# A transformer layer on one core: first statistics on VectorE, the attention division on GpSimd, the last eight heads' reciprocals spread inside the chip

## The chip, the cores and the metric

The kernel runs on one core of one Trainium2 chip. The time is device microseconds of that core for one execution; the median of three runs is 2064.39 us (2062.08 to 2064.6). The core has TensorE (PE, with its weight loads as PEld), VectorE (DVE), ScalarE (ACT), GpSimd (POOL), and SyncE (SP), which here only issues DMAs.

## The reference

One pre-norm layer for 32 batches of 512 tokens and 256 channels, 16 heads of 16 channels, all in float32:

```python
def layer(x):                                   # x: 32 x 512 x 256
    x = x + attention(layernorm(x))
    return x + ffn(layernorm(x))

def attention(x):
    q, k, v = split(x @ qkv_w.T)                # 16 heads of 16
    q, k = rotary(q), rotary(k)
    s = q @ k.T * 16 ** -0.5 + min(pos_k - pos_q, 0) * slope[h] * 8.0
    return concat(softmax(s) @ v) @ proj_w.T + proj_b

def ffn(x):
    return x @ W.T + b + (x @ V_r) @ C.T        # rank 32 correction
```

## The kernel before

Five programs, one for each engine, are written out by hand and meet only at semaphores. All of them walk over the same slots, `for slot in range(FIRST_SLOT, END_SLOT)`, from -21 to 523; slot 16 b + h is the slot of head h of batch b. A table at the top of the file gives each step its slot (or its half slot) relative to a batch: `QK`, `V`, `PROJ`, `FFN`, `XT`, `X2T` are half slots of matmuls, `DIVIDE` those of the division, `ROTATE`, `SWAP`, `SUMS`, `HIGH`, `LOW` the steps that make the operands of the scores, `NORM1`, `NORM2` GpSimd's layernorm work. An engine takes its instructions in that order and waits where data is missing.

In each slot TensorE makes the scores of one head twice. The first time (`max_scores`, L479, four tiles of 128 queries in `ps_s`, or in `ps_t` for the first 11 heads) VectorE finds row maxima (`row_maximum`, L738). The maxima of eight heads are split in two parts by GpSimd (`split_max`, L1113 and L1115), turned and put into the operand `at` as two more rows. Eleven slots later the scores are made transposed (`exp_scores`, L489), VectorE adds the bias of the diagonal blocks (`diagonal_bias`, L748), ScalarE takes the exponential (L1001), and one slot later TensorE multiplies by the values (`weighted_values`, L502). A column of ones in the values gives the row sums. Between these TensorE does one filler per half slot, all in one bank `ps_misc`: the QKV products (L441 and L454), the transposes of the normalised tokens (`turn_tokens`, L428) or of the maxima (L512), the projection and the FFN (both L454).

The end of attention for batch b: ScalarE copies `ps_o` to `o_sb` each four heads (L1034). SP sends the outputs to `num` (L1275). The row sums go to DRAM, come back as `den` with one row for 64 numbers, VectorE takes reciprocals in slot 30 (L756), they go to DRAM again, and in slot 31 SP brings them back as `spread` (L1232), each copied to 16 partitions. VectorE multiplies `spread` by `num` in two halves (`divide`, L764, half slots 66 and 67) and counts `attn_done`. The projection (half slot 68) waits for both; so do SP's `num` transfers of the next batch, and behind these on SP's queue is the swap of halves for the rotary embedding (L1298).

Layernorm 1 of a batch: ScalarE takes mean and sum of squares (`take_mean` L900, `take_squares` L905), GpSimd the power -1/2 (L1077), the centring (L1081) and the scaling (L1086), all at slot -16 of the batch, behind the fourth rotary chunk of the batch before it (slot 0). Batch 0 is done ahead of the loop, batch 1 at slots -7 and -4.

Two instructions on the queue of TensorE have no reader: `unread_products` (nine ahead of slot 0, five in slot 11) and `keep_busy` at the end (L551, L561), and in the first 11 slots each score is made twice (`unread_scores`, L555).

The beginning: SP loads the tokens, four tables of rows, six weights and six tables. TensorE turns the QKV weights (`turn_weights`, L520), then tokens and low-rank factors, then QKV chunks; `finish_weights` (L537 to L545) stands at slot -8, ahead of the last quarter of the second chunk. VectorE makes the slope rows (L706 to L710), scales the QKV weights (L692, L694), orders the projection weights, builds the bias table `alibi` (L794), copies weights and clears `ps_o` (L801), for which TensorE waits at slot -4; then it adds up the first operands (L807 to L812), and SP stacks them into `at` (`stack`, L1215).

The end: of the last batch, heads 0 to 11 take the way through DRAM (`GATHER_LAST` to `SPREAD_LAST`, slots 25 and 26). For heads 12 to 15 the row sums are sent to `den` directly (L1057, L1322), and TensorE spreads their reciprocals with a 0/1 matrix `to_head` (L652, 64 output rows). `last_batch_sums` holds VectorE's tail: two products for the first 12 heads (L849, L850), the reciprocals (L852), the product for the last four (L855), and then layernorm 2 and the FFN by tiles of 128 tokens.

## Time and profile before

The profiled execution took 2064.41 us; its span from first to last instruction is 2063.1 us, 1.3 us less. Its mean granted TensorE clock is 0.997 of full.

| engine | busy us | share of the span | instructions |
|---|---|---|---|
| PE | 2022.0 | 98% | 31664 |
| DVE | 1892.5 | 92% | 5430 |
| ACT | 1523.1 | 74% | 2548 |
| POOL | 1307.1 | 63% | 1096 |

Busy time counts neither waits nor the issue of DMAs. The chain of work that ended last lies on PE for 89% of the span and on DVE for 4%, of which L764 is 1%. In the 40 slices of the page PE is at 9 tenths or more from the third to the 39th; the first two, some 100 us, and the last hold nearly all its idle time. In a timeline each line gives the start, the duration, the engine, the line of the kernel and the operation with what it writes and reads; in brackets stands how long the engine had been idle before it and who released it.

### The profile page before, as it was taken

What the parts mean: (1) busy time and instruction counts of PE and PEld (TensorE: products, weight loads), DVE (VectorE), ACT (ScalarE), POOL (GpSimd) and SP (SyncE); (2) the same over time, 40 slices, a digit from 0 to 9 for tenths busy, and PEclk for the clock granted to TensorE, in tenths of its full rate; (3) what the DMA queues carried; (4) which work ended last, traced back from release to release, by engine and by line L of the source; (5) the groups of instructions that cost most, each with busy time, mean ns of one, the idle gap of its engine ahead of it and who ended that gap; (6) DMA issues with size and microseconds to landing.
All of it is one profiled execution on the core that took longest, in us unless ns stands there. A gap on an engine that the chain in (4) does not pass through costs nothing.

```text
span 2063.1 us, 78189 instructions
## 1 busy us (share of the span) xinstructions
PE 2022.0 (98%) x31664; PEld 1149.0 (56%) x31664; DVE 1892.5 (92%) x5430; ACT 1523.1 (74%) x2548; POOL 1307.1 (63%) x1096
## 2 busy tenths in 40 slices
PE   6999999999999999999999999999999999999997
PEld 3455555555555555555555555555555555555554
DVE  6899999999999999999999999999999999999983
ACT  2478777787777787777777777777877777777663
POOL 4557666667666667666677666676766676766522
PEclk9999999999999999999999999999999999999999
DMA  5343443444344444334444344444444344343421
GB/s 145 108 122 102 125 119 108 119 135 121 105 118 109 123 132 122 111 109 118 117 127 129 105 116 119 108 127 130 108 118 124 98 128 138 101 122 107 110 65 38
DMA packets 177765, 236.55 MB, mean 115 GB/s; under 512 B 30348, under 2 KB 115708, under 8 KB 177404
## 3 DMA queue, kind: packets, MB, share of 16 engines
q1 hardware_dynamic: 164400, 226.33, 39.0%
q10 hardware_dynamic: 13004, 5.23, 0.9%
q8 instruction: 249, 4.08, 0.9%
q14 instruction: 112, 0.92, 0.1%
HBM read 53.48 MB, written 18.86 MB: 35 GB/s over the span
## 4 chain that ended last, share of the span: by engine, by line
PE 89%; DVE 4%; issue 2%; ACT 1%; POOL 0%; DMA 0%; SPq 0%; DVEq 0%; POOLq 0%
PE ps_s L479 30%; PE ps_o L502 21%; PE ps_misc L454 17%; PE ps_misc L441 13%; PE ps_misc L428 3%; PE ps_t L489 3%; DVE junk L738 2%; PE ps_misc L512 2%; DVE attn_t L764 1%; ACT pt L1001 0%; DVE ps_t L748 0%; DVE row_max L738 0%; PE ps_t L678 0%; PE ps_t L638 0%; PE ps_s L551 0%
## 5 line engine op out<-in xcount | busy, mean ns | idle before, releaser
L738 DVE CUSTOM_DVE_ANT_1 junk<-ps_s,alibi 128x512 bf16<-128x512 f32 x1972 | 1283.6, 688 | 108.7 <-PE ps_s L479 85.8
L1001 ACT ACTIVATE pt<-ps_t 128x1024 f32<-128x1024 f32 x1024 | 1048.8, 1025 | 413.4 <-DVE ps_t L748 406.5
L489 PE MATMUL ps_t<-at 64*128 64x512 f32 x2048 | 763.8, 452 | 4.6 <-ACT pt L1001 4.3
L479 PE MATMUL ps_s<-at 64*128 64x512 f32 x2004 | 760.1, 456 | 3.5 <-DVE row_max L738 2.7
L502 PE MATMUL ps_o<-pt,v_one 128*17 128x128 f32 x16384 | 638.8, 273 | 0.2
L502 PEld LDWEIGHTS ps_o<-pt,v_one 128*17 128x17 f32 x16384 | 443.6, 98 | 193.4 <-issue 45.9
L748 DVE SCALAR_TENSOR_TENSOR ps_t<-behind,slope,ps_t 128x256 f32<-128x256 f32 x1024 | 492.0, 481 | 15.7 <-PE ps_t L489 15.6
L479 PEld LDWEIGHTS ps_s<-at 64*128 64x128 f32 x2004 | 334.1, 184 | 249.0 <-issue 117.1
L489 PEld LDWEIGHTS ps_t<-at 64*128 64x128 f32 x2048 | 338.9, 184 | 16.7 <-ACT pt L1001 12.5
L1170 POOL TENSOR_TENSOR halves<-rope_a,swapped 128x512 fp32r<-128x512 f32 x126 | 159.6, 1289 | 254.4 <-DMA swapped<-rope_b 254.4
L441 PE MATMUL ps_misc<-xt,wqkv_t 128*32 128x256 f32 x4096 | 308.0, 391 | 3.0 <-DVE ps_o L801 1.1
L1149 POOL TENSOR_TENSOR rope_b<-raw,rope_sin 128x512 f32<-128x512 f32 x128 | 163.9, 1280 | 184.1 <-ACT raw L983 180.4
L441 PEld LDWEIGHTS ps_misc<-xt,wqkv_t 128*32 128x32 f32 x4096 | 91.9, 109 | 143.5 <-issue 81.5
L738 DVE DVE_READ_ACCUMULATOR2_ANT row_max<- 128x1 f32 x2048 | 169.1, 83 | 0.0
L1151 POOL TENSOR_TENSOR rope_a<-raw,rope_cos 128x512 f32<-128x512 f32 x128 | 164.2, 1283 | 0.0
L1177 POOL TENSOR_TENSOR halves<-rope_a,halves 128x512 fp32r<-128x512 f32 x126 | 160.1, 1296 | 0.0
L1173 POOL TENSOR_TENSOR rope_a<-rope_a,swapped 128x512 f32<-128x512 f32 x126 | 159.8, 1293 | 0.0
L454 PE MATMUL ps_misc<-wqkv_t,xt 128*32 128x256 f32 x2048 | 143.3, 386 | 0.7 <-ACT raw L983 0.7
L1113 POOL TENSOR_TENSOR max<-row_max,ones 128x32 fp32r<-128x32 f32 x64 | 15.4, 241 | 202.5 <-DVE row_max L738 202.5
L454 PE MATMUL ps_misc<-proj_t,attn_t 128*32 128x256 f32 x1984 | 132.8, 385 | 7.0 <-DVE attn_t L764 7.0
L454 PE MATMUL ps_misc<-ffn_t,x2t 128*32 128x256 f32 x1984 | 132.7, 385 | 0.5 <-DVE y L772 0.4
L983 ACT COPY raw<-ps_misc 128x512 f32<-128x512 f32 x128 | 74.7, 584 | 46.5 <-PE ps_misc L441 43.9
(120 smaller groups left out, 1770.6 us busy)
## 6 DMA issues: line engine op xcount, KB each, us to landing
at<-halves SPq DMA_DIRECT2D x192, 512.0 KB, 3.9
swapped<-rope_b SPq DMA_DIRECT2D x256, 128.0 KB, 2.4
x_in<-in_L_attn_x_dram SPq DMA_DIRECT2D x32, 512.0 KB, 5.6
num<-o_sb SPq DMA_DIRECT2D x512, 32.0 KB, 2.3
spread<-recip_dram SPq DMA_DIRECT2D x127, 128.0 KB
x_res<-in_L_attn_x_dram SPq DMA_DIRECT2D x31, 512.0 KB, 4.3
out_dram<-y SPq DMA_DIRECT2D x31, 512.0 KB, 3.3
at<-turned SPq DMA_DIRECT2D x60, 64.0 KB
```

Source lines behind the costliest of these rows:

```text
L441: ins = pe.matmul(bank[q * QUARTER:(q + 1) * QUARTER, columns], wqkv_t[:, kc, col:col + QUARTER], xt[:, kc, columns], start=(kc == 0), sto ...
L454: ins = pe.matmul(bank[q * QUARTER:(q + 1) * QUARTER, part * C:(part + 1) * C], src[:, kc, tok:tok + QUARTER], weight[:, kc, :], start=(kc ...
L479: pe.matmul(scores_bank(n, t), operand(n, 0)[:, t * P:(t + 1) * P], operand(n, 1), start=True, stop=True).then_inc(s_done, 1)
L489: pe.matmul(ps_t[:, j, :], operand(n, 1)[:, j * P:(j + 1) * P], operand(n, 0), start=True, stop=True).then_inc(t_done, 1)
L502: ins = pe.matmul(ps_o[32 * t:32 * t + D + 1, hh, :], v_one[:, b % 2, j, h, :], pt[:, h % 2, j, t * P:(t + 1) * P], start=(j == 0), stop=( ...
L738: dve.tensor_tensor_reduce(unused, scores_bank(n, t), table, 1.0, LOWEST, ALU.add, ALU.max, row_max[:, hb % 2, t, hh:hh + 1]).then_inc(max ...
L748: dve.scalar_tensor_tensor(out=blocks, in0=pattern, scalar=slope8[:, h:h + 1], in1=blocks, op0=ALU.mult, op1=ALU.add).then_inc(diag_done, 1)
L1001: act.activation(pt[:, h % 2, 2 * pair:2 * pair + 2, :], ps_t[:, 2 * pair:2 * pair + 2, :], ACT.Exp).then_inc(exp_done, 1)
L1149: pool.tensor_tensor(rope_b[:, q_or_k, :], raw[:, :], rope_sin[:, :], ALU.mult) \
L1151: pool.tensor_tensor(rope_a[:, q_or_k, :], raw[:, :], rope_cos[:, :], ALU.mult) \
L1173: pool.tensor_tensor(rope_a[:, s, :], rope_a[:, s, :], swapped[:, s, :], ALU.add) \
L1177: pool.tensor_tensor(halves[:, s, 1, :], rope_a[:, s, :], halves[:, s, 0, :].bitcast(F32), ALU.subtract).then_inc(low_done, 1)
```

## The change

Middle of the run. VectorE's `divide` is gone. GpSimd makes the same two products in slot 32 of the batch, behind the split of the maxima and ahead of the fourth rotary chunk. GpSimd's statistics and centring of layernorm 1 move from slot -16 to slot -17 of their batch; the scaling stays.

Beginning. For batch 0 VectorE takes the statistics with `bn_stats` and `bn_aggr`, GpSimd only the power, and VectorE writes `x_hat` in four instructions, behind the slope steps and ahead of the first `rows_of`. The waits for weights are split: identity and QKV weights have a semaphore of their own. TensorE turns tokens first; the QKV weights and the factors follow at slot -12. The scaling of the QKV weights is ordered so that the first two chunks are released ahead of the rest. `finish_weights` moves to slot -7, behind the second chunk. The stacks of the first eight heads are issued as two halves by head parity with their own semaphores, and head 0 waits for its half alone. GpSimd's work for batch 1 moves from slots -7 and -4 to slots 0 and 1, behind the fourth rotary chunk of batch 0. Unread products: seven instead of nine ahead of slot 0, two instead of five in slot 11; head 0 has no unread scores.

End. Only heads 0 to 7 of the last batch take the way through DRAM, in slots 21 to 24. The row sums of heads 8 to 11 go to `den` directly by four transfers at slot 24; `to_head` is 64 x 1024 and gives 128 output rows; one product on VectorE covers channels 128 to 255. One keep-busy product fewer stands on each side of the spread. VectorE writes `x_hat` of tile t - 1 behind the variance of tile t.

```diff
-DIVIDE = (66, 67)
+DIVIDE = 32
+CENTRE = -17
-EARLY_NORM = -7
+EARLY_NORM = 0
-GATHER_LAST, RECIPROCAL_LAST, PARK_LAST, SPREAD_LAST = (LAST * H + k for k in (25, 25, 26, 26))
+GATHER_LAST, RECIPROCAL_LAST, PARK_LAST, SPREAD_LAST = (LAST * H + k for k in (21, 22, 23, 24))
-ROWS_B = 96
+ROWS_B = 64
+EARLY = 2
...
             for slot in range(FIRST_SLOT, END_SLOT):        # TensorE
                 if slot == -12:
+                    turn_weights()
+                    for kc in range(KC):
+                        turn_factors(kc)
                     pe.wait_ge(qkv_scaled, 1)
-                if slot == -8:
+                if slot == -4:
+                    pe.wait_ge(qkv_scaled, 2)
+                if slot == -7:
                     finish_weights()
...
                 if slot == 0:
-                    unread_products(9)
+                    unread_products(7)
...
                         if slot == T_LAG and t == 0:
-                            unread_products(5)
+                            unread_products(2)
...
-            keep_busy(3)
+            keep_busy(2)
             pe.wait_ge(pick_loaded, 16)
             pe.wait_ge(last_recip, 1)
             for part in range(2 * T):
-                ins = pe.matmul(ps_s[HALF:P, 0, part * CHUNK:(part + 1) * CHUNK], to_head[:, part, :],
+                ins = pe.matmul(ps_s[:, 0, part * CHUNK:(part + 1) * CHUNK], to_head[:, part, :],
                                 den[ROWS_B:P, :], start=True, stop=True)
             ins.then_inc(last_spread, 1)
-            keep_busy(1)
...
-            def divide(b, kc):                              # VectorE
-                if kc == 0:
-                    dve.wait_ge(num_placed, 16 * T * G * (b + 1))
-                    dve.wait_ge(spread_placed, 16 * G * (b + 1))
-                    if b:
-                        dve.wait_ge(x1_done, 2 * b)
-                dve.tensor_tensor(attn_t[:, kc, :], spread[:, kc, :], num[:, kc, :], ALU.mult).then_inc(attn_done, 1)
...
+            def first_statistics():
+                dve.wait_ge(x_loaded, 16)
+                for t in range(T):
+                    dve.bn_stats(stats[:, t, :], x_in[:, t, :]).then_inc(first_stats, 1)
+                for t in range(T):
+                    dve.wait_ge(first_stats, t + 1)
+                    dve.bn_aggr(mean_var[:, t, :], stats[:, t, :]).then_inc(first_aggr, 1)
+                for t in range(T):
+                    dve.wait_ge(first_aggr, t + 1)
+                    dve.tensor_scalar(var_eps[:, 0, t:t + 1], mean_var[:, t, 1:2], EPS, float(C), ALU.add, ALU.mult) \
+                        .then_inc(first_veps, 1)
...
+            def first_normalised():
+                dve.wait_ge(rstd_done, 1)
+                for t in range(T):
+                    ins = dve.tensor_scalar(x_hat[:, t, :], x_in[:, t, :], mean_var[:, t, 0:1], rstd[:, 0, t:t + 1],
+                                            ALU.subtract, ALU.mult)
+                ins.then_inc(xhat_done, 1)
...
             for slot in range(FIRST_SLOT, END_SLOT):        # GpSimd
+                b = batch_at(slot, CENTRE)
+                if b and b > 1:
+                    deviation1(b)
+                    centre1(b)
                 hb = half_at(slot, 8)
                 if hb is not None:
                     split_max(hb)
                 b = batch_at(slot, NORM2)
                 if b is not None:
                     normalise2(b)
+                b = batch_at(slot, DIVIDE)
+                if b is not None:
+                    pool.wait_ge(num_placed, 16 * T * G * (b + 1))
+                    pool.wait_ge(spread_placed, 16 * G * (b + 1))
+                    if b:
+                        pool.wait_ge(x1_done, 2 * b)
+                    for kc in range(KC):
+                        pool.tensor_tensor(attn_t[:, kc, :], spread[:, kc, :], num[:, kc, :], ALU.mult).then_inc(attn_done, 1)
...
                 b = batch_at(slot, NORM1)
                 if b and b > 1:
-                    deviation1(b)
-                    centre1(b)
                     normalise1(b)
...
+                    if EARLY <= g < G - 1 and b == LAST:    # SP
+                        for t in range(T):
+                            sp.dma_start(last_rows(g, t), last_row(t)).then_inc(last_den, 16)
```

## Rows read from the trace of the kernel before

**Rows 1.** One window: PE, PEld, DVE, ACT, POOL busy, clock, DMA share, GB/s

```profile
140.00:1996.00 1856.00, 1846.77 (x29608) 1058.40 (x29607) 1757.15 (x5050) 1428.46 (x2378) 1219.51 (x1010) 1.00 0.42 117
```

**Rows 2.** Waits of PE, 140 to 1990 us: total us, times, longest us

```profile
PE ps_misc L454 <- DVE attn_t L764: 7.0, 28, 0.3
```

**Rows 3.** Timeline of PE, 1010 to 1030 us, around a projection's start

```profile
1020.95 0.50 PE L479 MATMUL ps_s<-at 64*128 64x512 f32 x1
...
1023.05 0.50 PE L479 MATMUL ps_s<-at 64*128 64x512 f32 x1
...
1024.06 1.07 PE L454 MATMUL ps_misc<-proj_t,attn_t 128*32 128x256 f32 x16 [0.27 <-DVE attn_t L764]
...
1025.49 0.49 PE L479 MATMUL ps_s<-at 64*128 64x512 f32 x1
...
1028.25 0.66 PE L428 MATMUL ps_misc<-ident,x_hat 128*128 128x128 f32 x4
```

**Rows 4.** Timeline of the other engines in the same stretch

```profile
1012.23 2.47 SPq L1232 DMA_DIRECT2D spread<-recip_dram  x4
...
1015.90 0.25 POOL L1115 TENSOR_TENSOR max<-row_max,max 128x32 f32<-128x32 f32 x1
...
1017.61 1.27 POOL L1149 TENSOR_TENSOR rope_b<-raw,rope_sin 128x512 f32<-128x512 f32 x1 [1.46 <-ACT raw L983]
...
1021.47 1.89 POOL L1081 TENSOR_TENSOR x_hat<-x_in,minus_mean 128x1024 f32<-128x1024 f32 x1
...
1022.93 0.98 DVE L764 TENSOR_TENSOR attn_t<-spread,num 128x512 f32<-128x512 f32 x1
...
1023.44 2.22 POOL L1086 TENSOR_TENSOR x_hat<-x_hat,rstd 128x1024 f32<-128x1024 f32 x1
...
1023.94 3.65 SPq L1275 DMA_DIRECT2D num<-o_sb  x4
```

**Rows 5.** Timelines of PE and DVE, 10 to 44 us

```profile
14.40 1.67 DVE L692 TENSOR_SCALAR wqkv_t<-ps_t 128x128 f32<-128x128 f32 x8 [1.36 <-PE ps_t L520]
...
17.80 1.93 PE L441 MATMUL ps_misc<-xt,wqkv_t 128*32 128x256 f32 x32 [0.46 <-ACT xt L893]
...
21.86 0.66 PE L537 MATMUL ps_s<-ident,halves 128*128 128x128 f32 x4
...
26.96 0.48 DVE L801 MEMSET ps_o<- 128x512 f32 x1 [0.18 <-DVE ffn_t L799]
...
27.50 3.51 PE L441 MATMUL ps_misc<-xt,wqkv_t 128*32 128x256 f32 x32 [1.09 <-DVE ps_o L801]
...
33.20 2.82 DVE L807 TENSOR_TENSOR halves<-rope_a,swapped 128x512 fp32r<-128x512 f32 x2 [5.75 <-DMA swapped<-rope_b]
...
35.80 7.99 PE L561 MATMUL ps_s<-wqkv_t,ident 128*128 128x512 f32 x18
```

**Rows 6.** Timelines, 50 to 84 us

```profile
51.38 2.52 POOL L1170 TENSOR_TENSOR halves<-rope_a,swapped 128x512 fp32r<-128x512 f32 x2 [3.10 <-DMA swapped<-rope_b]
...
64.86 0.69 DVE L738 CUSTOM_DVE_ANT_1 pt<-ps_t,alibi 128x512 bf16<-128x512 f32 x1 [0.64 <-issue]
...
71.67 6.25 PE L561 MATMUL ps_s<-wqkv_t,ident 128*128 128x512 f32 x10
```

**Rows 7.** The chain that ended last, 2034 to 2063 us: start, us, what

```profile
2038.45 2.53 DMA spread<-recip_dram
...
2041.90 3.25 PE ps_t L638 x32
...
2050.05 0.61 PE ps_t L638 x8
...
2054.88 0.33 DVE x_hat L880
```

**Rows 8.** Timeline, 2038 to 2044 us

```profile
2040.60 2.61 SPq L1324 DMA_DIRECT2D num<-o_sb  x4
...
2042.36 0.55 DVE L852 RECIPROCAL den<-den 32x64 f32<-32x64 f32 x1
```

More of the change, by code:

```diff
@@ L401, in chunk_of, with last_rows @@
             return b, c // 2, c % 2
+        def last_rows(g, t):
+            first = ROWS_B + 32 * (g - EARLY) + 8 * t
+            return den[first:first + 8, :]
         def last_row(t):
@@ L422, in turn_tokens @@
                 bank = misc_bank(kind, b, kc)
-                if (kind, b, kc) == ("xt", 0, 0):
-                    pe.wait_ge(first_xhat, 1)
-                else:
-                    pe.wait_ge(ready, ready_count)
+                pe.wait_ge(ready, ready_count)
                 for t in range(T):
@@ L524, in turn_factors @@
             def turn_factors(kc):
+                if kc == 0:
+                    pe.wait_ge(weights_loaded, 16 * len(weights))
                 for a in range(2):
@@ L686, in scale_qkv_weight @@
                 dve.wait_ge(qkv_turned, 1)
-                for kc in range(KC):
-                    for chunk in range(4):
+                for chunk in (0, 2, 1, 3):
+                    for kc in range(KC):
                         col = kc * 3 * C + chunk * P
@@ L824, in vector_program @@
                         denominators(b)
-                    for kc in range(KC):
-                        b = complete_at(now, DIVIDE[kc])
-                        if b is not None:
-                            divide(b, kc)
                     for u in range(2):
@@ L877, in last_batch_sums @@
                 variance(t)
-            for t in range(T):
-                dve.wait_ge(last_rstd, t + 1)
-                dve.tensor_scalar(x_hat[:, t, :], x1[:, t, :], mean_var[:, t, 0:1], rstd[:, 1, t:t + 1],
-                                  ALU.subtract, ALU.mult).then_inc(last_hat, 1)
+                if t:
+                    normalised(t - 1)
+            normalised(T - 1)
             for t in range(T):
@@ L1002, in exponentials @@
                                ACT.Exp).then_inc(exp_done, 1)
-            for t in range(T):
-                take_mean(0, t)
-            for t in range(T):
-                take_squares(0, t)
             for slot in range(FIRST_SLOT, END_SLOT):
                 nt = head_at(slot, T_LAG)
-                if slot == -8:
+                if slot == -7:
                     act.wait_ge(weights_turned, 1)
@@ L1036, in scalar_program @@
                     exponentials(nt, 1)
-                if gg is not None and gg < NB * G - 1:
+                if gg is not None and gg < NB * G - G + EARLY:
                     place_denominators(gg)
@@ L1160, in pool_program @@
                     centre1(1)
-                if slot == -4:
+                if slot == EARLY_NORM + 1:
                     normalise1(1)
@@ L1216, in stack, with stack_rows @@
                     .then_inc(stacked, 16)
+            def stack_rows(r, part, q_low, k_low, placed):
+                whole = halves[:, :, :, :]
+                src = bass.AP(whole.tensor, whole.offset + r * HALF * 4 * N + q_low * N,
+                              [[4 * N, HALF], [(2 + k_low - q_low) * N, 2], [1, N]]).bitcast(F32)
+                rows_of_part = slice(r * HALF + part, (r + 1) * HALF, STEP)
+                sp.dma_start(at[rows_of_part, 0, 0, :, :, :].bitcast(F32).rearrange("x i s n -> x (i s) n"), src) \
+                    .then_inc(placed, 16)
             def clear_max(b):
@@ L1244, in sync_program @@
                 sp.dma_start(dst, src).then_inc(rows_loaded, 16)
+            for dst, src in qkv_weights:
+                sp.dma_start(dst, src).then_inc(qkv_loaded, 16)
             for dst, src in weights:
@@ L1273, in sync_program @@
                     sp.wait_ge(o_copied, gg + 1)
+                    if EARLY <= g < G - 1 and b == LAST:
+                        for t in range(T):
+                            sp.dma_start(last_rows(g, t), last_row(t)).then_inc(last_den, 16)
                     for t in range(T):
@@ L1282, in sync_program @@
                     sp.wait_ge(attn_done, KC * LAST)
-                    for g in range(G - 1):
+                    for g in range(EARLY):
                         src = recip_dram[LAST, HG * g:HG * (g + 1), :].rearrange("(o i) q -> o i q", o=1) \
@@ L1304, in sync_program @@
                     sp.wait_ge(high_done, 2 * hb + 2)
-                    stack(hb, 0, 0, 0)
+                    if hb == 0:
+                        for r in range(2):
+                            stack_rows(r, 0, 0, 0, (first_stacked, stacked)[r])
+                    else:
+                        stack(hb, 0, 0, 0)
                 b = batch_at(slot, -5)
@@ L1312, in sync_program @@
                     sp.wait_ge(low_done, 2 * hb + 2)
-                    stack(hb, 1, 1, 0)
-                    stack(hb, 2, 0, 1)
+                    if hb == 0:
+                        for r in range(2):
+                            stack_rows(r, 1, 1, 0, (first_stacked, stacked)[r])
+                            stack_rows(r, 2, 0, 1, (first_stacked, stacked)[r])
+                    else:
+                        stack(hb, 1, 1, 0)
+                        stack(hb, 2, 0, 1)
                     if hb == 0:
```

92 lines of the change are left out of this document (49 added, 43 removed).

## The prediction

> **What bounds the kernel now.** I read the windows first. From 140 to 1996 us, nine tenths of the run, TensorE shows work for 1846.77 of 1856 us at full granted clock, VectorE for 1757.15, GpSimd for 1219.51 [rows 1]. So one engine is the bound, and only what makes TensorE wait is worth anything there. The waits of TensorE in that stretch have one large entry: the projection product (L454) waits for `attn_t`, written on VectorE at L764, 28 times and 7.0 us in all [rows 2]. The timeline shows what one such wait costs. The pairs of score products (L479) start at 1020.95, 1023.05 and 1025.49: the half slot with a full filler is 2.10 us long, the one behind the second product by the reciprocals 2.44 us [rows 3]. I looked at 28 batches between 200 and 1900 us: each has one such half slot, nearly all of 2.41 to 2.44 us. The loss is then 0.32 us a batch by starts, 0.25 by the recorded wait (7.0 / 28).
>
> Then the two ends, where TensorE isn't full: the beginning (0 to 84 us) by timelines, the last 30 us by the chain of waits.
>
> **Middle: the products move from VectorE to GpSimd.** Removed: two instructions of VectorE a batch. The second took 0.98 us, 1022.93 to 1023.91, and the projection product started at 1024.06 [rows 3, 4]. Added: two of GpSimd; the nearest row is its product of the same size, 1.27 us [rows 4], so 2.6 us with the gap. When can they start? The four transfers of `spread` are issued from 1012.23 over 2.47 us [rows 4], so the last starts near 1014.1; the same transfer took 2.53 us to land in the last batch [rows 7], so they are there by 1016.7 to 1017.3. GpSimd ends its split of the maxima at 1016.15 [rows 4]. The products run from about 1017.3 to 1019.9, and `attn_t` is ready 4 us ahead of 1024.06.
>
> What is queued behind them on GpSimd: the two rotary products of the fourth chunk (from 1017.61 now [rows 4]), the statistics, the centring and the scaling of the next-but-one batch. The centring has been taken out of that place and put a slot sooner, in front of the wait for the maxima. So GpSimd does 2.6 us more and about 3.2 us less between the maxima and the scaling (1.89 us for the centring [rows 4], the rest the statistics): rotary to 1022.4, scaling to 1024.3, where it ends now at 1025.66 [rows 4]. TensorE turns `x_hat` at 1028.25 [rows 3]: a cover of 3.6 us. The late rotary product delays a swap by DMA that today waits behind `num` on SP's queue; `num` waits for `attn_done` itself and goes at 1023.94, at the end of the second product [rows 4]. With the products done at 1019.9 that queue moves sooner, not later. ScalarE isn't touched here.
>
> Two engines and one memory path: the first contact is in these rows already. GpSimd's centring runs 1021.47 to 1023.36, the VectorE product starts at 1022.93 and takes 0.98, ending 0.55 after it; GpSimd's scaling, started at 1023.44, takes 2.22 us where I take 1.89 alone [rows 4]. The Trainium skill (SBUF — State Buffer, "Who interferes with whom") says that a VectorE instruction with two SBUF inputs and a GpSimd instruction that reads SBUF exclude each other for their whole length; the trace agrees, with 0.98 and 2.22. By it the move takes away a collision, since VectorE's other work in the loop has one operand in PSUM. The Trainium skill (GPSIMD Engine Reference, "Engine selection") also says to keep elementwise products off GpSimd, as two-input ones are about twice as slow there. The rows agree with the ratio (1.27 against 0.98, and a VectorE product without contact is shorter still); that it doesn't matter here is my reading of the cover above, and the other outcome is rival 2.
>
> Value: 30 batches (0 to 29 lie in the full stretch; that of batch 30 falls where TensorE waits anyway) by 0.32 = **-9.6 us**; bounds 28 x 0.25 = -7.0 and 30 x 0.34 = -10.2. What is late next: nothing else waits for more than 1 us in all there, so TensorE's own work.
>
> **Beginning.** The statistics of the first batch go from ScalarE and GpSimd to VectorE. I estimate `x_hat` ready near 10.1 us instead of 12.5 to 15. TensorE now turns the tokens first and the QKV weights after, so the weights are turned near 15.9 (now the scaling starts at 14.40 [rows 5]): VectorE's queue behind it (slope rows, the projection's order, the bias table, copies, a memset) shifts later by about 1.6 us. That queue ends with the memset of `ps_o` at 27.44, and TensorE's 27.50 is released by it [rows 5]: new time 29.1. Gained on another path: turning the other weights (from 21.86, about 4 us) sat before the last quarter of the second chunk [rows 5] and moves behind it, so the swap of halves lands near 28.8, not 33.2; the three pairs of sums, of which the first pair took 2.82 [rows 5] because GpSimd ran beside it, then run alone, and the first scores' operands land near 38. But TensorE gets to slot 0 only through its own work: 27.50 to 35.80 is 8.30 us, of which 3.51 is a chunk at half clock [rows 5] (others of that size take 1.93 [rows 5]). So 29.1 + 8.3 = 37.4, and seven unread products at 7.99 / 9 = 0.89 make 43.6; now 43.79. Value -0.1 with the half clock, -1.7 if the clock holds; the longer pause ahead of it (2.7 us instead of 1.1) speaks for the fall. I take **0**, range -1.7 to +0.5.
>
> Then a loss. GpSimd's work for batch 1 (statistics 1.4, centring and scaling 1.9 each: 5.3 us with the gaps) moves behind the fourth rotary chunk. Today that chunk ends about 4.5 us after the first score (a last quarter and a copy of 0.6 each, a wait, and two products of 1.27) and the sums start at 51.38 = first score + 7.65, released by the swap [rows 6]. Now GpSimd is free only at + 9.8: the sums of heads 8 to 15 start 2.2 us later, and so do their operands, for which score 8 already waits today (VectorE starts it at 64.86 after 0.64 idle [rows 6]). VectorE is the bound here (maxima back to back), and loses **+2.2**, range 0 to +2.5.
>
> Slot 11: two unread products instead of five. They took 6.25 us for ten records (two each), the first three at half clock by the starts of their weight loads (0.85 apart, so 1.7 a product) [rows 6]; two take about 3.5 if the clock falls again, 1.8 if not. VectorE sat idle through them. Value **-2.75**, bounds -4.4, and -1.0 if the half clock then lasts into the filling of the pipeline. Beginning together: -0.55, range -6 to +2.
>
> **End.** Now attention channels 0 to 127 of the last batch wait for reciprocals through DRAM: the spread lands at 2040.98, the first half of the projection runs 2041.90 to 2045.15 at half clock after the pause, then come three keep-busy products (0.89 each), the spread inside the chip, one more keep-busy, and the second half starts at 2050.05 [rows 7]. Afterwards only heads 0 to 7 go through DRAM, gathered four slots sooner, so `spread` is no longer late: I put VectorE free at 2038.5, the end of its last addition; then the first half runs 2039.3 to 2041.2 (1.93 as in [rows 5]), two keep-busy to 43.0. The reciprocals of the last group start at 2042.36 and take 0.55 [rows 8], so they are ready by then: spread products 43.0 to 44.1, eight as before but 128 wide. The next wait is `num`: four transfers issued from 2040.60 over 2.61 us [rows 8], the last one from about 42.55, landing (2.53 as above, or less) by 45.2. The product with it, 0.7 us: second half at 2046.0 instead of 2050.05, **-4.0**; if transfers are a microsecond slower or the clock falls in the gap, -2.5; -4.6 if they land in 2.0. The four transfers per group that now also go at slot 24 are covered, nothing waits for SP there. Last, `x_hat` of tile 0 is written after the second tile's variance and not after the fourth's, now at 2054.88 [rows 7]: 1.7 us sooner, but the fourth tile ends as before and TensorE's four tiles behind it save only the first one's share: **-0.8**, range 0 to -1.5. End: -4.8, range -2.5 to -6.
>
> **Sum** against the profiled execution, 2064.41 us (span 2063.1; the median of the runs is 2064.39): -0.55 - 9.6 - 4.8 = -15.0, so **2049.4**. The ends together give -22 and -7.5.
>
> **Rivals.** 1. The wait at the projection is replaced at its own place. In the same half slot the bank `ps_misc` is being emptied by ScalarE and the maxima of VectorE run late, so the 0.32 may stay though the products are gone. For it: VectorE's own load (95%). Against: the other half slots with the same bank hand-over are 2.10 long. The middle gives 0, time 2064.4 - 5.4 = 2059.0. Chance 0.12.
> 2. Slower: the products on GpSimd become the late link. They wait for the spread, which goes through DRAM, and everything behind them on GpSimd stands. It decides once GpSimd's block slips by more than the 3.6 us of cover before 1028.25, that is if the spread lands after 1021 or the instructions take 3.1 us instead of 1.27. At 5 us of slip, 1.4 us a batch: 30 x 1.4 = 42, less 5.4: 2101. Nothing in the rows shows such a length. Chance 0.05.
> 3. The rearranged beginning costs: the clock falls twice more (1.7 each), batch 1 comes 2.5 later and slot 11 gives 1: +5 instead of -0.55; 2055. Chance 0.13. With rival 1 together it would be within 0.2% of no change (0.03, not counted above).
> 4. The change doesn't do what it says at the end: reciprocals inside the chip still wait for `num` landing late. -0.8 instead of -4.8: 2053.4. Chance 0.07.
> The forecast has the remaining 0.60.
>
> **How the numbers follow.** The range takes in the forecast's bounds (2042.4 to 2056.9), rivals 3 and 4, and rival 1: 2043 to 2060, leaving out rival 2 and the joint case. A measurement of this kernel can tell about 0.2%, 4.1 us, so "faster" is below 2060.3: forecast, rivals 1, 3 and 4 less a tenth of rival 1's and 3's spread: 0.88. Slower: rival 2 and a small rest, 0.06. Same: 0.06.
>
> **What would show it.** Middle: the wait L454 on `attn_t` gone, the long half slot 2.10, GpSimd's two products of 1.3 us ended before the projection by 3 us. Beginning: TensorE released at about 29, first score at 42 to 44, score 8 waiting for its operands by 2 to 3 us, slot 11 shorter by 3. End: second half of the projection 8 us behind the last copy of `o_sb` and not 11. Wrong if a GpSimd row in slot 0 is over 2.5 us, if `x_hat`'s transposes appear with a wait on GpSimd, or if the half slot stays at 2.4.

## The result, and the profile after

| | median us | runs | profiled execution | its span | its TensorE clock |
|---|---|---|---|---|---|
| before | 2064.6 | 5 (2062.08 to 2067.09) | 2064.41 | 2063.1 | 0.997 |
| after | 2055.82 | 5 (2053.65 to 2056.4) | 2056.35 | 2055.0 | 0.993 |

The ratio is 0.9954, with a 95% interval from 0.9939 to 0.9968: faster by 8.8 us, where I had written 2049.4, which is 15 us faster. Three marks in the two traces cut the time into parts: the first exponential, the start of ScalarE's last copy of `o_sb`, and the end.

| stage | before | after | difference | predicted |
|---|---|---|---|---|
| first score at | 43.73 | 48.24 | +4.5 | 0 |
| first exponential at | 79.66 | 84.69 | +5.0 | -0.55 |
| from there to the last copy of `o_sb` | 1958.64 | 1949.67 | -9.0 | -9.6 |
| from there to the end of the span | 24.80 | 20.64 | -4.2 | -4.8 |

The middle and the end came within 0.6 us of what was written, each. The beginning did not: it is the whole miss but for 1.2 us.

The page of the kernel after: busy time by engine, and the group of the moved products.

```profile
PE 2018.2 (98%) x31646; PEld 1145.9 (56%) x31646; DVE 1855.4 (90%) x5383; ACT 1522.5 (74%) x2532; POOL 1367.8 (67%) x1153
...
L1173 POOL TENSOR_TENSOR attn_t<-spread,num 128x512 f32<-128x512 f32 x62 | 78.3, 1285 | 53.7 <-issue 52.0
```

The chain that ended last is now on PE for 92% of the span, 89% before. VectorE has 37 us less and GpSimd 61 us more; the 62 products alone are 78.3 us, the rest of GpSimd's work has got shorter. The window over the middle, which answers to [rows 1] (it ends at 1990, 6 us sooner):

```profile
140.00:1990.00 1850.00, 1847.80 (x29631) 1055.72 (x29631) 1721.81 (x4998) 1435.20 (x2391) 1287.84 (x1074) 1.00 0.42 118
```

TensorE now shows no work for 2.2 us of 1850. Its longest wait in that stretch, to be held against [rows 2]:

```profile
PE ps_s L487 <- DVE row_max L753: 0.7, 3, 0.2
```

The entry of 7.0 us on `attn_t` is gone, and nothing has taken its place. The timeline of one batch, which answers to [rows 3, 4]:

```profile
1016.55 0.25 POOL L1143 TENSOR_TENSOR max<-row_max,max 128x32 f32<-128x32 f32 x1
...
1017.57 2.53 POOL L1173 TENSOR_TENSOR attn_t<-spread,num 128x512 f32<-128x512 f32 x2 [0.76 <-issue]
...
1021.53 0.49 PE L487 MATMUL ps_s<-at 64*128 64x512 f32 x1
...
1022.52 1.91 POOL L1114 TENSOR_TENSOR x_hat<-x_hat,rstd 128x1024 f32<-128x1024 f32 x1
...
1023.63 0.49 PE L487 MATMUL ps_s<-at 64*128 64x512 f32 x1
...
1024.29 1.07 PE L460 MATMUL ps_misc<-proj_t,attn_t 128*32 128x256 f32 x16
...
1025.73 0.50 PE L487 MATMUL ps_s<-at 64*128 64x512 f32 x1
```

The products end at 1020.10, 4.2 us ahead of the projection product at 1024.29. The three score pairs start 2.10 us apart: the half slot of 2.44 is gone. The scaling takes 1.91 and no longer 2.22, and it ends at 1024.43; TensorE turns `x_hat` at 1028.50, 4.1 us later.

The timeline of the beginning after, to be held against [rows 5, 6]:

```profile
18.49 1.39 POOL L1181 TENSOR_TENSOR rope_b<-raw,rope_sin 128x512 f32<-128x512 f32 x1 [10.60 <-ACT raw L1012]
...
18.78 1.39 DVE L723 TENSOR_SCALAR num<-num,pt 128x512 f32<-128x512 f32 x1
19.84 1.44 POOL L1183 TENSOR_TENSOR rope_a<-raw,rope_cos 128x512 f32<-128x512 f32 x1
20.20 1.63 DVE L724 SCALAR_TENSOR_TENSOR attn_t<-x,pt,num 128x512 fp32r<-128x512 f32 x1
21.76 3.23 DVE L816 COPY halves<-pt 128x64 f32<-128x64 f32 x8
...
25.05 1.12 PE L547 MATMUL ps_s<-ident,halves 128*128 128x128 f32 x4 [4.71 <-DVE halves L816]
...
31.99 0.69 DVE L828 COPY ffn_t<-ps_o 128x512 f32<-128x512 f32 x1 [2.94 <-PE ps_o L555]
...
33.45 3.64 PE L447 MATMUL ps_misc<-xt,wqkv_t 128*32 128x256 f32 x32 [1.50 <-issue]
...
58.13 0.63 PE L434 MATMUL ps_misc<-ident,x_hat 128*128 128x128 f32 x4 [2.31 <-POOL x_hat L1114]
...
79.44 3.51 PE L571 MATMUL ps_s<-wqkv_t,ident 128*128 128x512 f32 x4
```

A window on it (the columns of [rows 1]):

```profile
26.00:38.00 12.00, 9.81 (x53) 5.81 (x56) 7.81 (x23) 1.46 (x4) 0.19 (x1) 0.50 0.23 62
```

Read it as a chain. GpSimd's rotary products of the first two chunks (from 18.49 and from 22.05) now fall on VectorE's slope rows and on its copies into `halves`. The step at L723 took 0.49 us when it ran alone at 11.16, and 1.39 here. Eight copies took 3.23; in the kernel before, without GpSimd beside them, they took 1.06. TensorE stood 4.71 us for them, its granted clock then went down to 0.50 (1.2 GHz), and `finish_weights` took 6.9 us (25.05 to 31.95) where at full clock it takes 4.0 (20.59 to 24.58 in a kernel below). Now VectorE waited for TensorE (2.94), the memset of `ps_o` came at 32.86, and TensorE was let go at 33.45.

The trace of the kernel before held this contact already, outside the rows that I had taken from it:

```profile
10.19 1.12 POOL L1129 TENSOR_TENSOR x_hat<-x_in,minus_mean 128x512 f32<-128x512 f32 x1
10.45 1.15 DVE L709 TENSOR_SCALAR num<-num,pt 128x512 f32<-128x512 f32 x1
...
20.52 1.28 POOL L1149 TENSOR_TENSOR rope_b<-raw,rope_sin 128x512 f32<-128x512 f32 x1 [5.46 <-ACT raw L983]
21.12 4.74 DVE L794 TENSOR_SCALAR alibi<-pt,slope 128x128 f32<-128x128 f32 x16
```

The same slope step takes 0.49 there at 18.35, with GpSimd idle, and the bias table `alibi` takes 3.20 in the kernel after, with GpSimd idle. So the rotary products met VectorE before the change too, but on the bias table, and TensorE turned the weights meanwhile.

The timeline of the end after, to be held against [rows 7, 8]; the last copy of `o_sb` is at 2034.36, and at 2038.30 before:

```profile
2035.36 1.93 PE L651 MATMUL ps_t<-proj_t,attn_t 128*32 128x256 f32 x32 [1.07 <-DVE attn_t L874]
...
2037.88 0.55 DVE L876 RECIPROCAL den<-den 64x64 f32<-64x64 f32 x1 [2.67 <-DMA den<-o_sb]
2039.13 2.00 PE L665 MATMUL ps_s<-den,rope_a 64*128 64x64 f32 x16
2041.27 0.69 DVE L880 TENSOR_TENSOR attn_t<-ps_s,num 128x512 f32<-128x512 f32 x1 [2.83 <-PE ps_s L665]
...
2042.01 3.49 PE L651 MATMUL ps_t<-proj_t,attn_t 128*32 128x256 f32 x32 [0.88 <-DVE attn_t L880]
...
2045.60 0.41 DVE L896 TENSOR_SCALAR x_hat<-x,mean_var,rstd 128x256 f32<-128x256 f32 x1
```

The second half of the projection starts 7.65 us behind the last copy (2042.01 - 2034.36), where it was 11.7.

### The profile page after: what moved, and what is told of

Same layout as the page of the kernel before. It is cut to its first block, busy times and chain, and to the rows that moved or that the text cites. A ratio compares the mean times of both kernels' runs of the same rounds, so it can differ in the third digit from the quotient of the medians.

```text
span 2055.0 us, 78156 instructions
## 1 busy us (share of the span) xinstructions
PE 2018.2 (98%) x31646; PEld 1145.9 (56%) x31646; DVE 1855.4 (90%) x5383; ACT 1522.5 (74%) x2532; POOL 1367.8 (67%) x1153
## 4 chain that ended last, share of the span: by engine, by line
PE 92%; DVE 1%; issue 1%; ACT 1%; POOL 0%; ACTq 0%; DVEq 0%; POOLq 0%
PE ps_s L487 31%; PE ps_o L510 22%; PE ps_misc L460 18%; PE ps_misc L447 13%; PE ps_misc L434 3%; PE ps_t L497 3%; PE ps_misc L520 2%; DVE junk L753 1%; ACT pt L1030 0%; PE ps_t L651 0%; PE ps_t L690 0%; PE ps_s L561 0%; DVE ps_t L763 0%; DVE x L779 0%; ACT x_res L940 0%
## 5 line engine op out<-in xcount | busy, mean ns | idle before, releaser
L1173 POOL TENSOR_TENSOR attn_t<-spread,num 128x512 f32<-128x512 f32 x62 | 78.3, 1285 | 53.7 <-issue 52.0
```

## Experiments: the middle

The theory: in the kernel before, VectorE's product meets GpSimd's centring, gets longer by it and holds up the projection. The rivals: the moved centring alone brings the gain, or the moved products alone. One kernel has both moves, two have one each.

**Both moves, nothing else.**

```diff
-DIVIDE = (66, 67)
+DIVIDE = 32
+CENTRE = -17
...
 # GpSimd: centring a slot sooner, products in slot 32; VectorE's divide is gone
```

> The kernel before with only the middle changed: the two products on GpSimd in slot 32, statistics and centring at slot -17. Theory: each of 30 batches loses its 0.32 us, beginning and end as before: 2064.6 - 9.6 = 2055, the wait of L454 on attn_t gone, all full half slots 2.10 us. Rival (another wait takes its place): 2064, half slot stays at 2.4.

Measured: 2054.15 against 2063.43 us, ratio 0.9965 (0.9946 to 0.9985). The middle took 1950.11 us, 8.5 less than before. The middle part alone is worth as much as the whole change.

**The centring alone moved.**

```diff
+CENTRE = -17
...
+                if b and b > 1:
+                    deviation1(b)
+                    centre1(b)
                 hb = half_at(slot, 8)
...
                 if b and b > 1:
-                    deviation1(b)
-                    centre1(b)
                     normalise1(b)
```

> The kernel before with only GpSimd's statistics and centring moved to slot -17; the products stay on VectorE. If the 0.32 us come from VectorE's added work as such, it stays near 2064. Rival: they come from the contact of the second product with GpSimd's centring (0.98 us where 0.69 is the time alone); with the centring gone from there most of the gain, about 0.29 x 30 = 8.7 us, comes with the products still on VectorE: 2056.

Measured: 2087.96 us, ratio 1.0122 (1.0107 to 1.0137): 24.5 us slower, where both of my readings had no loss. The timeline of its middle:

```profile
1031.36 1.89 POOL L1087 TENSOR_TENSOR x_hat<-x_hat,rstd 128x1024 f32<-128x1024 f32 x1
...
1031.98 1.83 DVE L765 TENSOR_TENSOR attn_t<-spread,num 128x512 f32<-128x512 f32 x1
...
1032.21 0.49 PE L480 MATMUL ps_s<-at 64*128 64x512 f32 x1
...
1034.86 0.50 PE L480 MATMUL ps_s<-at 64*128 64x512 f32 x1 [0.48 <-DVE row_max L739]
...
1037.60 0.49 PE L480 MATMUL ps_s<-at 64*128 64x512 f32 x1
```

With the centring out of the way, the scaling starts sooner and falls on the first product. That product takes 1.83 us, as it ends 0.56 behind GpSimd's instruction and not sooner. The maxima behind it on VectorE are late. Two half slots (1032.21 to 1037.60) take 5.39 us; in the kernel before the pair with the long half slot takes 4.54 (1020.95 to 1025.49) [rows 3]. 28 of the 62 products take 1.75 to 1.83 us. The difference, 0.85 us, in 28 batches would be 24 us (an estimate from this one batch); the middle is 22.1 us longer. So the place of a GpSimd instruction that nobody waits for there decides about 24 us, by what it does to one VectorE instruction of 0.69 us.

**The products alone moved.**

```diff
-DIVIDE = (66, 67)
+DIVIDE = 32
...
 # centring and scaling stay at slot -16, behind the fourth rotary chunk
```

> The kernel before with only the two products moved to GpSimd; statistics and centring stay behind the fourth rotary chunk. By the sum of rows the scaling then ends near 1027.6 in the batch shown, against transposes at 1028.25: the cover is nearly used up but holds, 2055 and no wait of TensorE on x_hat. If GpSimd is late link after all: a wait of the transposes (L428) on GpSimd, each us of it 30 us in the total.

Measured: 2063.43 us, ratio 1.0001 (0.999 to 1.0011), where I had expected 2055 and no wait on `x_hat`. TensorE's longest entry among the waits of the middle; none there is for `attn_t`:

```profile
PE ps_misc L428 <- POOL x_hat L1074: 9.0, 12, 1.7
```

The gain is there and is given back. GpSimd has 2.6 us more ahead of the scaling, and TensorE waits for `x_hat` in 12 batches, 9.0 us in all. This is rival 2's mechanism, at a fifth of its size (9.0 against 42): my cover was 3.6 us, of which the moved centring and statistics gave 3.2, so little is left without them. Both moves are needed together.

**No contact, products left on VectorE.** Is it the contact, or VectorE's load? GpSimd keeps the centring at -17 and waits with the scaling until VectorE's products are done.

```diff
+CENTRE = -17
...
                 if b and b > 1:
-                    deviation1(b)
-                    centre1(b)
+                    if b >= 3:
+                        pool.wait_ge(attn_done, KC * (b - 2))
                     normalise1(b)
```

> The kernel before with statistics and centring at slot -17 and, from batch 3 on, the scaling held until VectorE's second product is done; the products stay on VectorE but meet no GpSimd instruction. If the 0.32 us a batch come from the contact (0.98 us where 0.69 is the time alone), the half slot falls from 2.42 to 2.1 to 2.15 and the time to about 2064 - 9 = 2055, as when the products are moved. If they come from VectorE's load as such (0.7 us more in a half slot that has 0.5 to spare), the half slot stays at 2.3 to 2.4 and the time near 2062 to 2064. With the scaling as in m2 free to meet the first product it was 2088.

Measured: 2057.05 against 2063.52 us, ratio 0.9966 (0.9953 to 0.9979); the middle 1951.41 us, 7.2 less than before. All products of the middle, in the kernel before (L764) and in this one (L765): duration in ns (least, median, greatest), first and last start, forms.

```profile
L764 DVE TENSOR_TENSOR attn_t<-spread,num x62: 681/690/982, 160.3 to 2001.1; 128x512 f32<-128x512 f32 x62
...
L765 DVE TENSOR_TENSOR attn_t<-spread,num x62: 682/686/691, 161.9 to 1995.3; 128x512 f32<-128x512 f32 x62
```

And one batch of it:

```profile
1020.08 0.50 PE L480 MATMUL ps_s<-at 64*128 64x512 f32 x1
...
1020.72 1.89 POOL L1087 TENSOR_TENSOR x_hat<-x_hat,rstd 128x1024 f32<-128x1024 f32 x1 [3.57 <-DVE attn_t L765]
...
1022.23 0.50 PE L480 MATMUL ps_s<-at 64*128 64x512 f32 x1
```

All 62 products take 0.69 us now, where 28 of them took 0.90 to 0.98 before, and the half slot is 2.15, not 2.44. The products are still on VectorE, so 7.2 of the 9 us are the contact. The rest, 1.3 to 1.7 us by the profiles, may be VectorE's load of 1.4 us a batch; the times (0.9966 against 0.9965) don't tell the two kernels apart, so that stays open.

## Experiments: the end and the beginning

**The end alone.**

```diff
-GATHER_LAST, RECIPROCAL_LAST, PARK_LAST, SPREAD_LAST = (LAST * H + k for k in (25, 25, 26, 26))
+GATHER_LAST, RECIPROCAL_LAST, PARK_LAST, SPREAD_LAST = (LAST * H + k for k in (21, 22, 23, 24))
-ROWS_B = 96
+ROWS_B = 64
+EARLY = 2
...
 # to_head 64 x 1024, direct row sums of heads 8 to 11, keep_busy(2); x_hat's order as in the change
```

> The kernel before with only the end changed. From the last copy of o_sb to the end of the span 24.8 us before and 20.6 after: if that is the end's own doing, 2064.6 - 4.2 = 2060.4 here. Rival: the end of the changed kernel was shorter because of its middle (VectorE free sooner), then under 2 us here.

Measured: 2059.92 against 2063.43 us, ratio 0.9983 (0.9975 to 0.9992), so -3.5 us (I had expected -4.2); the last stage took 21.84 us, 3.0 less than before. Its timeline, with the last copy of `o_sb` at 2039.06:

```profile
2047.04 0.69 DVE L860 TENSOR_TENSOR attn_t<-ps_s,num 128x512 f32<-128x512 f32 x1 [3.88 <-DMA num<-o_sb]
...
2047.78 2.93 PE L644 MATMUL ps_t<-proj_t,attn_t 128*32 128x256 f32 x32 [1.96 <-DVE attn_t L860]
```

Here `num` lands last, 8.0 us behind the copy, as rival 4 had it: one of its four transfers took 3.7 us to land, where in the kernel after none took more than 2.2. The second half starts 8.7 behind the copy, partly at half clock. In the kernel after, which has the same end, the spread was last (6.9 behind the copy).

**The beginning of before, with the new middle and end.**

```diff
 # after, with these back as before:
-EARLY_NORM = 0
+EARLY_NORM = -7
-                    unread_products(7)
+                    unread_products(9)
-                            unread_products(2)
+                            unread_products(5)
...
 # statistics on ScalarE and GpSimd, finish_weights at slot -8, one stack of eight heads
```

> The kernel before with middle and end changed and its own beginning. In the changed kernel the first exponential starts 5.0 us later than before (84.69 against 79.66). Theory (the new beginning costs what the profile shows): first exponential at 78 to 81, 2064.6 - 9.0 - 3.5 = 2052, faster than both kernels. Rival (the beginning's time is made up later by the middle, so the parts don't add): 2056 as the changed kernel.

Measured: 2052.66 against 2062.4 us, ratio 0.9952 (0.994 to 0.9963), so -9.7 us where I had expected -12.6; after has 0.9954. Each ratio is known to about 0.0012, so the times allow the rearranged beginning anything from a gain of 3 us to a loss of 4. The profile of this kernel doesn't settle it either, as its old beginning was a long one.

```profile
27.30 3.64 PE L448 MATMUL ps_misc<-xt,wqkv_t 128*32 128x256 f32 x32 [1.32 <-DVE ps_o L799]
```

The release at 27.30 is that of before, but the first score came at 47.29, not 43.73: half clock lasted from 27 to about 40 us here, and to 30.8 in before. This profiled execution (2057.02) is also the longest of the five, the others being 2050.3 to 2052.8. Six profiles with the old beginning have the first exponential between 78.4 and 81.3, this one at 84.3; the two of the changed kernel have 84.7 and 84.75. So by the profiles the changed beginning costs 4.7 us against the mean of those six (80.0), and 4.1 with this one among them (80.6). The times don't confirm it. The middle alone gives 9.3 us, the end alone 3.5, the whole change 8.8, which would leave a loss of 4.0, but the three intervals together leave some 5 us of doubt, and this kernel, which has both parts, gave 9.7 and not 12.8. A loss of a few microseconds is what the profiles show; that the runs lose as much is not shown.

**Batch 1's layernorm back in slots -7 and -4.**

```diff
-EARLY_NORM = 0
+EARLY_NORM = -7
-                if slot == EARLY_NORM + 1:
+                if slot == -4:
```

> The changed kernel with batch 1's statistics, centring and scaling back at slots -7 and -4 of GpSimd. Theory: TensorE's wait of 2.3 us for x_hat of batch 1 goes, score 8 is no longer 3.3 us late against the first score: first exponential at 81.5, total 2055.8 - 3.2 = 2052.6. Rival: the work collides with VectorE's copies and sums ahead of slot 0 and the first score comes later by as much: 2056.

Measured: 2054.78 us, ratio 0.9961 (0.9949 to 0.9972), beside 0.9954 of after: no difference, where I had expected 3.2 us. In the profile the wait of 2.31 for `x_hat` is gone, and from the first score to the unread products of slot 11 it is 29.49 us instead of 31.20: 1.7 us sooner. The kernel before takes 27.94 there. (From the first score to the first exponential it is 34.91 instead of 36.45, but this span also holds the clock of slot 11: after in its second profile has 34.84, with the wait for `x_hat` in it.)

**TensorE kept busy ahead of `finish_weights`.**

```diff
                 if slot == -7:
+                    pe.wait_ge(qkv_scaled, 2)
+                    unread_products(5)
                     finish_weights()
```

> The changed kernel with five unread products on TensorE in the pause of 4.7 us ahead of finish_weights. Theory: the half clock is what makes these products late (ready at 31.9 instead of 29), so VectorE's clearing of ps_o comes 3 us sooner and the first score at 43.5 to 45.2 instead of 48.2: total 2051 to 2053. Rival: TensorE waits for VectorE's ordering copies and their followers in any case, the clock only fills a pause: first score at 48, 2056.

Measured: 2053.65 us, ratio 0.9961 (0.9948 to 0.9973): no difference from after. The profiled execution is the longest of the six (2060.88, the others 2052.6 to 2054.1); its middle is 5.2 us longer than after's. The timeline:

```profile
20.61 4.56 PE L571 MATMUL ps_s<-wqkv_t,ident 128*128 128x512 f32 x10
...
25.41 0.66 PE L547 MATMUL ps_s<-ident,halves 128*128 128x128 f32 x4 [0.24 <-DVE halves L818]
...
31.17 3.64 PE L447 MATMUL ps_misc<-xt,wqkv_t 128*32 128x256 f32 x32 [1.50 <-issue]
```

The clock held: the same four transposes take 0.66 and not 1.12, TensorE is let go 2.3 us sooner, the first score is at 45.91, also 2.3 sooner. The copies still took 3.24. So of the 4.35 us by which the release missed my 29.1, 2.3 are the clock; the other 2.1 are left for the VectorE steps. The pause of 1.5 ahead of 31.17 then brings the half clock back.

**The copies for `finish_weights` ahead of the second slope rows.**

```diff
                 rows_of(0)
                 scale_qkv_weight()
-                rows_of(1)
+                return rows_of
...
-            slope_parts()
+            rows_of = slope_parts()
...
             dve.tensor_copy(vc_t, flat_o[0:R_LORA, :]).then_inc(prepared, 1)
+            rows_of(1)
```

> The changed kernel with VectorE's ordering of the projection weights (L816) and the factor copy (L819) ahead of the second rows of slopes. Now these copies take 3.23 us (1.06 before) from 21.76, beside GpSimd's rotary products, and TensorE pauses 4.7 us for them. Theory: moved ahead of the rotary products they end by 18.9, TensorE runs finish_weights from 20.4 at full clock, is released near 28.7 instead of 33.4, first score near 43.6, total 2051. Rival: the bias table and the slope rows behind them are then late by as much: 2055 to 2056.

Measured: 2053.73 us, ratio 0.9954 (0.9941 to 0.9967): again no difference from after; I had expected 2051. The timeline:

```profile
18.98 1.40 DVE L720 TENSOR_SCALAR x<-x,slope_of_row 128x512 f32<-128x512 f32 x1
...
20.41 1.38 DVE L721 CAST num<-x 128x512 fp32r<-128x512 f32 x1
20.59 0.66 PE L547 MATMUL ps_s<-ident,halves 128*128 128x128 f32 x4
...
29.84 0.48 DVE L831 MEMSET ps_o<- 128x512 f32 x1 [0.18 <-DVE ffn_t L829]
...
30.43 3.64 PE L447 MATMUL ps_misc<-xt,wqkv_t 128*32 128x256 f32 x32 [5.86 <-issue]
```

Ahead of GpSimd's products the eight copies took 1.05 us, and `finish_weights` ran 4.5 us sooner at full clock. But the slope rows took the contact instead (1.40, 1.38, 1.38 and 1.64 against 0.47, 0.43, 0.49 and 0.75), the memset was still behind them, and TensorE stood 5.86 us: release at 30.43 (28.7 expected), first score at 45.21. The contact goes to whichever step stands there; a step that stands behind the memset doesn't hold up the release.

**After once more, and a combined kernel.** One kernel is the changed one, unaltered. In the other the slope rows go behind the memset, batch 1's layernorm back to slots -7 and -4, and one keep-busy product stands between spread and second half.

```diff
-EARLY_NORM = 0
+EARLY_NORM = -7
-                if slot == EARLY_NORM + 1:
+                if slot == -4:
...
             ins.then_inc(last_spread, 1)
+            keep_busy(1)
             pe.wait_ge(last_attn, 1)
...
-                rows_of(1)
+                return rows_of
...
-            slope_parts()
+            rows_of = slope_parts()
...
             dve.memset(ps_o[:, :, :], 0.0).then_inc(prepared, 1)
+            rows_of(1)
```

> The changed kernel once more, on the same chip as the other two and with a second profile. The late beginning is a property of the order of the instructions, so: TensorE's pause of 4.7 us ahead of finish_weights, release near 33, first score at 47 to 48.5. If it was an accident of that one execution, first score at 43 to 45. Time 2054 to 2056.

> The changed kernel with batch 1's work on GpSimd back at slots -7 and -4, VectorE's ordering and factor copies ahead of the second rows of slopes and these rows behind the clearing of ps_o, and one keep-busy product behind the spread at the end. Theory: VectorE reaches the clearing 3 us sooner than with the copies alone moved (release near 26 instead of 30.4), no wait for batch 1's x_hat, first score near 40, first exponential near 75 to 77, against 84.7; total 2064 - 9 - 4 - 4 = 2047. Rival: the stack of the first heads (ready near 38) or the half clock then bounds the first score: 43, total 2050.

Measured on one chip, against 2063.52 us of before. After took 2054.92, ratio 0.9959 (0.9947 to 0.9971). Its second profile:

```profile
33.59 3.64 PE L447 MATMUL ps_misc<-xt,wqkv_t 128*32 128x256 f32 x32 [1.50 <-issue]
...
81.03 1.98 PE L571 MATMUL ps_s<-wqkv_t,ident 128*128 128x512 f32 x4
```

The contact is there again (1.39, 1.63 and 3.23 for the same steps), with a pause of 4.70, and the release is within 0.14 us of the first profile. What comes behind it scatters. Half clock lasted longer here, and the first score came at 49.91, 1.7 later and outside the 47 to 48.5 that I expected. In slot 11 the clock held (1.98 for four records instead of 3.51), so the first exponential is at 84.75 all the same.

The combined kernel: 2047.18, ratio 0.9922 (0.991 to 0.9934). The intervals don't meet: it beats both kernels, the changed one by 7.7 us. Its timeline:

```profile
19.12 7.35 DVE L824 TENSOR_SCALAR alibi<-pt,slope 128x128 f32<-128x128 f32 x16
...
28.17 3.17 PE L447 MATMUL ps_misc<-xt,wqkv_t 128*32 128x256 f32 x32 [3.06 <-issue]
28.87 2.00 DVE L722 CAST num<-x 128x512 fp32r<-128x512 f32 x1
```

The release is at 28.17 (my 29.1 was for the changed kernel), the first score at 42.32, the first exponential at 74.66, 10 us sooner than in after; the middle is 1949.49, the end 19.95. The bias table takes 7.35 us in contact instead of 3.20 and is still early enough. The total of 2047 was expected, its parts less so: I had the release near 26 and the first score near 40. Part of the 10 us is the clock, which held in slot 11 (1.98 for its four records); how much of it the order of instructions earns, this one profile doesn't tell.

## Why the prediction was right and wrong, step by step

**Middle: right.** I gave -9.6 (bounds -7.0 and -10.2); the profiles show -9.0 here and -8.5 with that part alone. The half slot went to 2.10, the products took 1.28 each with 4.2 us to spare (4 written), TensorE waits for nobody for more than 0.7 us in all. One sum of mine was off without harm: from 1024.3 to 1028.25 the cover is 3.95 us, not 3.6. Rival 1 (wait replaced at its place) is out; rival 2 is out for this change, and the kernel with the products alone moved shows its mechanism. The reading of 0.98 and 2.22 in [rows 4] as a contact held: without contact both are at 0.69 and 1.9. The Trainium skill's rule on exclusion (SBUF — State Buffer, "Who interferes with whom") is borne out, with 1.83 us for a product of 0.69. Its advice to keep elementwise products off GpSimd (GPSIMD Engine Reference, "Engine selection") has the ratio right, 1.28 against 0.69, but followed in the kernel before it costs 9.0 us against the change, and 1.3 to 1.7 where the scaling is held back.

**Beginning: wrong, and the step that failed is this one:** "VectorE's queue behind it ... shifts later by about 1.6 us", hence "new time 29.1". I shifted the queue as a block with the durations of [rows 5], and used the contact for the middle and for the three sums, but not for this queue. The shift itself was small: the scaling of the weights started at 14.83, not 15.9 (14.40 before), and the second slope rows 0.42 us later than before. What moved more is the other engine. The first chunk came 2.0 us sooner, as I wanted, and with it GpSimd's rotary products: 18.49 instead of 20.52. They left the bias table, which got shorter by 1.5 us (4.74 to 3.20), and met two slope steps and the eight copies: 0.49, 0.75 and 1.06 us became 1.39, 1.63 and 3.23, 3.95 us more. TensorE stood 4.71 us for the copies, and the clock that I had at risk only behind the release fell ahead of it. Release 33.45 (33.59 in the second profile) instead of 29.1.

Behind the release it took 14.8 us to the first score, where I had written 14.5; that this came so close is in part luck, as the second profile has 16.3 and kernels with the old beginning 15.9 to 20.0. Keeping the clock up gave 2.3 us back, and the kernel with copies first and the slope rows behind the memset had its release at 28.17. These are profiles; of the times only those of that last kernel are clear of after's.

The two small terms. Slot 11 shorter: -2.75 written, -2.74 found (3.51 against 6.25), though the second profile has -4.3, at full clock. Batch 1 later: +2.2 written, +3.3 found, which is outside its range of 0 to +2.5: from the first score to slot 11's unread products it is 31.20 us (31.12 in the second profile) and not 27.94. The start of the sums was right, 9.71 us behind the first score (9.8 written). What I had not in the term is TensorE's own wait: the transposes of batch 1's tokens stood 2.31 us for `x_hat`, the sign that I had named for being wrong, and the clock fell behind it (the next four transposes take 1.11 us at 59.84, not 0.66). With the layernorm back in its place 1.7 of the 3.3 are gone; for the other 1.6 I have no cause.

So from first score to first exponential the two make +0.5 (36.45 against 35.93). What happened is close to rival 3, which had 0.13: +5 and 2055, where the profiles say +5.0 and the median 2055.82. Its mechanism was only half right: it had the clock and a late batch 1, not the contact that holds back the release.

**End: right in kind, 0.6 short.** The second half was to come 4.0 sooner and came 4.0 sooner, but by another last link: the spread took 2.00 us (1.1 written, from 1.07 in the chain of the kernel before) and ended 6.8 us behind the copy, while `num`, which I had as the last at 6.9, was there by then. So the number is right by luck. The 0.8 for the earlier `x_hat` was not got in this execution: tile 0 was ready by 2046.0, but the second half ran at half clock (3.49 us and not 1.93) after the pause of 0.88, the keep-busy products behind it ended at 2047.4, and the transposes come behind them. In the repeat the second half took 1.93, and the last stage 19.82 us: -5.0. In the kernel with the end alone it is -3.0 by the profile, -3.5 by the times. Over all profiles the old end takes 23.5 to 25.1 us and the new one 19.8 to 21.8, so -4.8 lies inside what executions scatter over. Rival 4's late `num` is seen in one of them, and cost about 1 us there, not 4.

**Sum.** -9.0, +5.0 and -4.2 make -8.2, against the -8.1 of the two spans.

## What to carry to other kernels

When a reordering slides one engine's queue in time, look at what the other engine does over the new stretch, and price each step by contact, not by its old duration; a VectorE step of half a microsecond can take nearly three times as long beside GpSimd. The trace at hand often has the price: look in it for the same step once alone and once beside the other engine. An off-path GpSimd instruction is not free to move for the same reason: here one such move cost 24 us. And put what TensorE waits for ahead of the contact and everything else behind it, since removing the contact from one step only hands it to the next.

## What the runs showed of the hardware that I had not expected

- VectorE steps with one SBUF input wait for GpSimd too. `tensor_scalar` and cast, 128x512 from SBUF to SBUF, took 1.38 to 1.40 us beside GpSimd products of 1.28 to 1.45, and 0.43 to 0.49 alone; in the best kernel a cast took 2.00 beside the scaling of 1.96. The Trainium skill names copy, cast and `tensor_scalar` as operations that can take the shared pair (SBUF — State Buffer, "Who interferes with whom"), and these rows agree; my prediction had weighed two-input products alone.
- Half clock (0.50, 1.2 GHz) did not last equally long after like pauses. After pauses of 1.1 and 1.3 us it held for 3.4 us in one execution with the old beginning and for some 13 us in another, so one profile of a beginning doesn't tell its length to better than some 4 us.
- Sixteen spread products of 64 x 128 weights by 64 columns took 2.00 us; sixteen of 32 x 64 weights by 64 columns 1.14, both at a granted clock of 1.00.
